# The opening of a two-layer adaLN kernel: four input transfers, matrix loads issued by ScalarE, the first modulation ahead of the first norm's variances, weight turning between two norms, late weight preparation on GpSimd

### What does this kernel compute?

```python
shifts, scales, gates = split(silu(c) @ wmod, 6)          # per layer; c is 2 x 128, wmod 128 x 768
h = layernorm(x) * (1 + scale) + shift                    # first norm of a half layer
# layer 0, attention half
h = h + causal_grouped_conv(layernorm(h), conv_w)         # kernel 4, 4 groups
n = layernorm(h); q, k, v = n @ Wq.T, n @ Wk.T, n @ Wv.T
h = h + v * cumsum(k * cumsum(q) / n_seen) / n_seen       # pooled attention
h = h + gelu(layernorm(h) @ Wb.T) @ Wu.T
x = x + shifted_gate * h                                  # gate's size is at least 0.25
# layer 0, feed-forward half: depthwise and pointwise conv, top 2 of 8 experts, small MLP
# layer 1, attention half: 32 query heads, 16 key/value heads of 64, ALiBi, causal softmax
# layer 1, feed-forward half: top 2 of 8 experts (router w_r1, w_r2), two refinement steps
```

### What does the change do?

The input comes in four transfers, each with its own semaphore, and the first chunk is turned when its own has landed. The weight matrices are issued from ScalarE's queue after GpSimd's first clear; SyncE issues the input, the two condition vectors (two strided transfers of 4-byte elements), the first modulation matrix, the raw conv weights, and then the vectors' rows and the rest. GpSimd waits for the conv weights alone. The Silu of the condition vectors is ScalarE's first computation, and the first layer's modulation (six small matmuls, twelve in the trace, as each float32 one runs in two passes) stands between the centering and the variances of the first norm. Of the seven groups of weights four are turned after the first norm's variances and three after the second norm's centering; two of the seven copies out of PSUM move to ScalarE. The second layer's modulation, the gates' shift, the reciprocals of the counts (in three parts), the conv taps and small constants move behind. The preparation of the last half layer's weights (halving, splitting a bias matrix into three bfloat16 parts) moves from VectorE after the last norm to GpSimd after the loads, and TensorE's router waits for the loads alone.

```diff
            ("L1_ffn_b_h1", 1), ("L1_ffn_expert_b1", 4), ("L1_ffn_b_s1", 1), ("L1_ffn_b_s2", 3),
-           ("L1_ffn_b_f1", 2), ("L1_ffn_b_f2", 1), ("L1_ffn_integration_weight", 1), ("L1_ffn_mu", 1),
-           ("L0_c", 2), ("L1_c", 2)]
+           ("L1_ffn_b_f1", 2), ("L1_ffn_b_f2", 1), ("L1_ffn_integration_weight", 1), ("L1_ffn_mu", 1)]
 REPEATED = {"L1_ffn_b_h1": 4, "L1_ffn_b_s1": 2}
...
     b2f = take(3 * P)
+    b2b = take(3 * P // 2).bitcast(BF16)
     assert top[0] <= NT * KV_HEADS * HEAD
-    b2b = take(3 * P // 2).bitcast(BF16)
     masks = take(E, N // 4).bitcast(mybir.dt.uint8)
...
-    first_loads = [
+    weight_loads = [
         (wr[:, W_Q, :], a["L0_attn_Wq"]), (wr[:, W_K, :], a["L0_attn_Wk"]), (wr[:, W_V, :], a["L0_attn_Wv"]),
...
         (wr[:, W_FFUP, 0:32], a["L0_ffn_ff_up_w"]),
-        (conv_raw, a["L0_attn_conv_w"].rearrange("o i k -> o (i k)")),
-        (wmod[:, 0, :], a["L0_wmod"]), (wmod[:, 1, :], a["L1_wmod"]),
+    ]
+    cond_loads = [(small[:, 36 + 2 * layer:38 + 2 * layer], a[f"L{layer}_c"].rearrange("b p -> p b")) for layer in range(2)]
+    row_loads = []
+    last_loads = [
+        (wmod[:, 1, :], a["L1_wmod"]),
         (small[:, 0:3], a["L0_ffn_dw_kernel"].rearrange("p o k -> p (o k)")),
...
         for k in range(REPEATED.get(name, 1)):
-            first_loads.append((wr[r:r + n, W_VEC, k * m:(k + 1) * m], flat.rearrange("(n m) -> n m", n=n)))
+            row_loads.append((wr[r:r + n, W_VEC, k * m:(k + 1) * m], flat.rearrange("(n m) -> n m", n=n)))
...
     def _(sp):
-        sp.dma_start(x_tok, x_dram).then_inc(sem("x_loaded"), 16)
+        for c in range(NC):
+            sp.dma_start(x_tok[:, 4 * c:4 * c + 4, :], x_dram[:, 4 * c:4 * c + 4, :]).then_inc(sem(f"x_loaded{c}"), 16)
+        for dst, src in cond_loads:
+            sp.dma_start(dst, src, allow_slow_non_contiguous=True).then_inc(sem("cond_loaded"), 16)
+        sp.dma_start(wmod[:, 0, :], a["L0_wmod"]).then_inc(sem("wmod0_loaded"), 16)
+        sp.dma_start(conv_raw, a["L0_attn_conv_w"].rearrange("o i k -> o (i k)")).then_inc(sem("conv_loaded"), 16)
         sp.wait_ge(sem("rows_cleared"), 1)
-        for dst, src in first_loads:
-            sp.dma_start(dst, src).then_inc(sem("weights_loaded"), 16)
+        for dst, src in row_loads:
+            sp.dma_start(dst, src).then_inc(sem("rows_loaded"), 16)
+        for dst, src in last_loads:
+            sp.dma_start(dst, src).then_inc(sem("last_loaded"), 16)
...
-        pool.wait_ge(sem("weights_loaded"), 16 * len(first_loads))
+        pool.wait_ge(sem("conv_loaded"), 16)
         for gr in range(4):
...
         g.memset(b2f, 0.0).then_inc(sem("late_cleared"), 1)
+        pool.wait_ge(sem("late_loaded"), 16 * len(late_loads))
+        link(g.tensor_scalar(s2, s2, 0.5, 1.0, ALU.mult, ALU.mult))
+        link(g.tensor_scalar(h2w, h2[:, 0:1].broadcast_to([P, P]), 0.25, 1.0, ALU.mult, ALU.mult))
+        link(g.tensor_copy(b2b, b2f))
+        for k in (32, 64):
+            link(g.tensor_tensor(b2f[k:k + 32, :], b2f[k:k + 32, :], b2b[k:k + 32, :], ALU.subtract))
+            link(g.tensor_copy(b2b[k:k + 32, :], b2f[k:k + 32, :]))
+        link(g.tensor_tensor(b2f[64:96, :], b2f[64:96, :], b2b[64:96, :], ALU.subtract))
+        link(g.tensor_copy(b2b[64:96, :], b2f[64:96, :]))
+        g.sem_inc(sem("late_ready"), 1)
         pool.wait_ge(sem("attn1_added"), NC)
...
         LOG_EXP = "natural_log_exp_and_others"
+        tables("silu_and_others")
+        act.wait_ge(sem("rows_cleared"), 1)
+        for dst, src in weight_loads:
+            act.dma_start(dst, src).then_inc(sem("weights_loaded"), 16)
+        act.wait_ge(sem("cond_loaded"), 32)
+        A(small[:, 32:36], small[:, 36:40], ACT.Silu).then_inc(sem("c_silu"), 1)
         tables(LOG_EXP)
         norm(0)
-        tables("silu_and_others")
+        for w in (0, 2):
+            act.wait_ge(sem("w_turned"), w + 1)
+            A(wt[:, 4 * w:4 * w + 4, :], bank[4 + w].rearrange("p (s f) -> p s f", s=4), ACT.Copy).then_inc(sem("w_copied_act"), 1)
+        norm(1)
         act.wait_ge(sem("cols_ready"), 1)
-        for layer in range(2):
-            o = ci[f"L{layer}_c"]
-            last = A(small[:, 32 + 2 * layer:34 + 2 * layer], col[:, o:o + 2], ACT.Silu)
-        last.then_inc(sem("c_silu"), 1)
-        A(small[:, 5:6], small[:, 4:5], ACT.Tanh, scale=0.5).then_inc(sem("shared_w"), 1)
-        tables(LOG_EXP)
-        for n in range(1, 4):
+        for n in range(2, 4):
             norm(n)
         tables("gelu_and_others")
+        act.wait_ge(sem("last_loaded"), 16 * len(last_loads))
+        A(small[:, 5:6], small[:, 4:5], ACT.Tanh, scale=0.5).then_inc(sem("shared_w"), 1)
...
             V.tensor_copy(ch(X, c), bank[c]).then_inc(sem("x_in"), 1)
-        dve.wait_ge(sem("counts_ready"), 1)
-        link(V.reciprocal(recip, recip))
-        for w in range(W_SLOTS // 4):
+        dve.wait_ge(sem("mod_done"), 1)
+        after(V.tensor_copy(mod[:, 0, :, :], bank[7][:, 0:12].rearrange("p (k b) -> p k b", k=6)), "mod_read", 1)
+        for k in (CA, CB):
+            link(V.tensor_scalar(mod[:, 0, k, :], mod[:, 0, k, :], 1.0, None, ALU.add))
+        norm_tail(0)
+
+        def copy_weights(w, count):
             dve.wait_ge(sem("w_turned"), w + 1)
-            after(V.tensor_copy(wt[:, 4 * w:4 * w + 4, :], bank[4 + w % 4].rearrange("p (s f) -> p s f", s=4)), "w_copied", w + 1)
+            after(V.tensor_copy(wt[:, 4 * w:4 * w + 4, :], bank[4 + w % 4].rearrange("p (s f) -> p s f", s=4)), "w_copied_dve", count)
+
+        for count, w in enumerate((1, 3, 4, 5, 6)):
+            copy_weights(w, count + 1)
         after(V.tensor_copy(col[:, :], wt[:, W_VEC, :]), "cols_ready", 1)
-        dve.wait_ge(sem("mod_done"), 1)
-        link(V.tensor_copy(mod[:, :, :, :], bank[5][:, 0:24].rearrange("p (l k b) -> p l k b", l=2, k=6)))
-        after(V.tensor_tensor(small[:, 6:7], bank[5][:, 24:25], vec("L0_ffn_pw_b"), ALU.add), "mod_read", 1)
-        for layer in range(2):
-            for k in (CA, CB):
-                link(V.tensor_scalar(mod[:, layer, k, :], mod[:, layer, k, :], 1.0, None, ALU.add))
-        norm_tail(0)
-        for k in range(3):
-            link(V.tensor_scalar(pw_taps[:, k, :], wt[:, W_PW, :], small[:, k:k + 1], None, ALU.mult))
-        for layer in range(2):
+        norm_tail(1)
+
+        def shift_gates(layer):
             for k in (GA, GB_):
...
                 link(V.tensor_tensor(mod[:, layer, k, :], small[:, 40:42], small[:, 42:44], ALU.mult))
-        dve.wait_ge(sem("shared_w"), 1)
-        link(V.tensor_scalar(small[:, 5:6], small[:, 5:6], 0.5, 0.5, ALU.mult, ALU.add))
-        V.tensor_scalar(halves[:, 0:3], col[:, ci["L1_ffn_b_s2"]:ci["L1_ffn_b_s2"] + 3], 0.5, None, ALU.mult)
-        link(V.tensor_scalar(halves[:, 3:4], small[:, 3:4], 0.5, None, ALU.mult))
-        link(V.tensor_scalar(small[:, 7:8], small[:, 5:6], -1.0, 1.0, ALU.mult, ALU.add))
-        norm_tail(1)
+
+        dve.wait_ge(sem("mod_done"), 2)
+        V.tensor_tensor(small[:, 6:7], bank[4][:, 12:13], vec("L0_ffn_pw_b"), ALU.add)
+        after(V.tensor_copy(mod[:, 1, :, :], bank[4][:, 0:12].rearrange("p (k b) -> p k b", k=6)), "mod_read", 2)
+        for k in (CA, CB):
+            link(V.tensor_scalar(mod[:, 1, k, :], mod[:, 1, k, :], 1.0, None, ALU.add))
+        shift_gates(0)
+        shift_gates(1)
+        dve.wait_ge(sem("counts_ready"), 1)
         for c in range(NC):
...
             V.scalar_tensor_tensor(ch(H0, c), bank[c], vec("L0_attn_conv_b"), ch(H0, c), ALU.add, ALU.add).then_inc(sem("conv_added"), 1)
+            if c < 3:
+                part = recip[:, (0, 342, 683, S)[c]:(0, 342, 683, S)[c + 1]]
+                link(V.reciprocal(part, part))
         norm_tail(2)
...
         norm_tail(3)
+        dve.wait_ge(sem("last_loaded"), 16 * len(last_loads))
+        for k in range(3):
+            link(V.tensor_scalar(pw_taps[:, k, :], wt[:, W_PW, :], small[:, k:k + 1], None, ALU.mult))
+        V.tensor_scalar(halves[:, 0:3], col[:, ci["L1_ffn_b_s2"]:ci["L1_ffn_b_s2"] + 3], 0.5, None, ALU.mult)
+        link(V.tensor_scalar(halves[:, 3:4], small[:, 3:4], 0.5, None, ALU.mult))
+        dve.wait_ge(sem("shared_w"), 1)
+        link(V.tensor_scalar(small[:, 5:6], small[:, 5:6], 0.5, 0.5, ALU.mult, ALU.add))
+        link(V.tensor_scalar(small[:, 7:8], small[:, 5:6], -1.0, 1.0, ALU.mult, ALU.add))
         for c in range(NC):
...
-        dve.wait_ge(sem("late_loaded"), 16 * len(late_loads))
-        link(V.tensor_scalar(s2, s2, 0.5, None, ALU.mult))
-        link(V.tensor_scalar(h2w, h2[:, 0:1].broadcast_to([P, P]), 0.25, None, ALU.mult))
-
-        link(V.tensor_copy(b2b, b2f))
-        for k in (32, 64):
-            link(V.tensor_tensor(b2f[k:k + 32, :], b2f[k:k + 32, :], b2b[k:k + 32, :], ALU.subtract))
-            link(V.tensor_copy(b2b[k:k + 32, :], b2f[k:k + 32, :]))
-        link(V.tensor_tensor(b2f[64:96, :], b2f[64:96, :], b2b[64:96, :], ALU.subtract))
```

(79 more changed lines are left out.)

### What did one profiled run look like?

The page is one execution under the profiler, slowest core; times in us unless marked ns, Lnnn a source line. Parts: engine busy times, 40 slices in busy tenths (PEclk is TensorE's granted clock), DMA queues, the critical chain, the costliest instruction groups (busy, mean ns, idle before and its releaser), DMA issues.

```text
span 1750.9 us, 26174 instructions
## 1 busy us (share of the span) xinstructions
PE 1625.1 (93%) x7190; PEld 884.2 (50%) x7190; DVE 1124.6 (64%) x2690; ACT 990.5 (57%) x2063; POOL 432.4 (25%) x632
## 2 busy tenths in 40 slices
PE   5878886899999999999999999999999969999995
PEld 4334332565555555555555555555555535344442
DVE  4644843676677677667767767776776545665545
ACT  2344452566666666666666666666666545554442
POOL 2000000344333333433433443333334200000000
PEclk7989987899999999999999999999999989999997
DMA  2000000000000000000000000000000100000000
GB/s 82 0 1 1 0 13 12 4 7 18 11 6 16 10 6 10 16 6 10 14 9 10 6 16 10 6 16 10 6 10 13 47 1 1 0 0 1 1 0 24
DMA packets 53953, 18.99 MB, mean 11 GB/s; under 512 B 43308, under 2 KB 52888, under 8 KB 53912
## 3 DMA queue, kind: packets, MB, share of 16 engines
q1 hardware_dynamic: 53912, 18.49, 4.0%
HBM read 9.04 MB, written 1.05 MB: 6 GB/s over the span
## 4 chain that ended last, share of the span: by engine, by line
PE 84%; DVE 8%; ACT 4%; issue 1%; SPq 1%; DMA 0%; POOL 0%; DVEq 0%; ACTq 0%; POOLq 0%
PE bank L1169 17%; PE bank L1156 15%; PE scores_ps L1130 10%; PE scores_ps L1131 8%; PE bank L1119 7%; PE scores_ps L1260 4%; PE bank L1177 4%; PE bank L1236 3%; PE bank L1260 3%; PE scores_ps L1113 2%; PE scores_ps L1072 1%; ACT ot L533 1%; SPq L304 1%; PE scores_ps L992 1%; PE scores_ps L1044 1%
## 5 line engine op out<-in xcount | busy, mean ns | idle before, releaser
L401 POOL TENSOR_SCALAR AR<-AR,rowinv 128x640 f32<-128x640 f32 (+7 forms) x512 | 379.9, 746 | 686.6 <-DVE rowinv L832 673.8
L827 DVE CUSTOM_DVE_ANT_0 AR<-scores_ps,AR 128x640 f32<-128x640 f32 (+7 forms) x512 | 382.3, 751 | 174.0 <-PE scores_ps L1131 151.1
L519 ACT ACTIVATE AR<-AR,negmax 128x640 f32<-128x640 f32 (+7 forms) x512 | 391.0, 768 | 6.3 <-DVE negmax L827 6.1
L1156 PEld LDWEIGHTS bank<-consts,AR 128*128 128x128 f32 x2304 | 266.1, 141 | 166.2 <-issue 97.8
L1169 PE MATMUL bank<-AR,v_head 128*64 128x512 f32 (+3 forms) x1536 | 332.4, 511 | 0.0
L1156 PE MATMUL bank<-consts,AR 128*128 128x128 f32 x2304 | 320.0, 275 | 1.5 <-ACT AR L543 1.5
L543 ACT ACTIVATE AR<-bank 128x512 f32<-128x512 f32 (+3 forms) x384 | 187.8, 489 | 222.6 <-PE bank L1156 218.4
L857 DVE COPY AR<-bank 128x512 f32<-128x512 f32 (+3 forms) x384 | 211.8, 552 | 83.1 <-PE bank L1156 76.2
L1130 PE MATMUL scores_ps<-k_hi,qA 128*128 128x512 f32 (+3 forms) x384 | 157.4, 410 | 3.4 <-DVE negmax L827 2.0
L1130 PEld LDWEIGHTS scores_ps<-k_hi,qA 128*128 128x128 f32 x384 | 72.2, 188 | 174.5 <-issue 104.1
L1130 PE MATMUL scores_ps<-k_hi,qB 128*128 128x512 f32 (+3 forms) x384 | 136.9, 356 | 0.0
(11 more groups left out here) (258 smaller groups left out, 2049.5 us busy)
## 6 DMA issues: line engine op xcount, KB each, us to landing
v_head<-AR SPq DMA_DIRECT2D x32, 256.0 KB, 2.9
wq<-in_L_attn_W_qkv SPq DMA_DIRECT2D x16, 64.0 KB, 1.8
wk<-in_L_attn_W_qkv SPq DMA_DIRECT2D x32, 32.0 KB, 1.7
wo<-in_L_attn_W_out SPq DMA_DIRECT2D x16, 64.0 KB, 1.7
out<-AR SPq DMA_DIRECT2D x4, 256.0 KB, 2.9
AR<-in_L_wmod SPq DMA_DIRECT2D x2, 384.0 KB
AR<-in_L_ffn_expert_w SPq DMA_DIRECT2D x1, 768.0 KB
AR<-in_L_ffn_expert_w SPq DMA_DIRECT2D x1, 512.0 KB
```

What stands on the lines that cost most here:

```text
L401: g.tensor_scalar(probs[c][j][h], probs[c][j][h], rowinv[:, 8 * c + i:8 * c + i + 1], 1.0, ALU.mult, ALU.mult).then_inc(sem("probs_ready"), 1)
L519: A(probs[c][j][h], biased[i % 2][:, 0:width[c][j]], ACT.Exp, scale=-1.0, bias=negmax[:, 8 * c + i:8 * c + i + 1], accum_out=rowsum[:, 8 * ...
L827: V.tensor_tensor_reduce(out=biased[i % 2][:, 0:n], in0=sp_[:, 0:n], in1=bias_tab[h][:, S - n:S], scale=-HEAD ** -0.5, scalar=3e38, op0=AL ...
L1156: t = nc.tensor.transpose(bank[4 + h][:, j * P:(j + 1) * P], probs[c][j][h][:, s * P:(s + 1) * P], ident)
```

### How fast was the old version?

| quantity | value |
|---|---|
| median of three runs (lowest to highest) | 1753.47 us (1753.41 to 1756.07) |
| the profiled execution's own time | 1752.73 us |
| its span in the profile | 1750.9 us |
| busy TensorE (matmul) | 1625.1 us, 93% |
| busy VectorE | 1124.6 us, 64% |
| busy ScalarE | 990.5 us, 57% |
| busy GpSimd | 432.4 us, 25% |
| chain that ended last | TensorE 84%, VectorE 8%, ScalarE 4%, issue 1%, SyncE queue 1% |
| granted TensorE clock, mean | 0.961 |

### Did it help?

The kernel now needs 1.6% less time.

| | before | after |
|---|---|---|
| median of 4 runs each (lowest to highest) | 1753.81 us (1753.41 to 1756.07) | 1726.74 us (1723.88 to 1728.43) |
| ratio of the times, with its 95% interval | | 0.9841 (0.9824 to 0.9859) |
| span of the profiled execution | 1750.9 us | 1726.2 us |
| busy TensorE, VectorE, ScalarE, GpSimd | 1625.1, 1124.6, 990.5, 432.4 us | 1619.5, 1120.4, 990.0, 438.5 us |
| granted TensorE clock, mean | 0.961 | 0.967 |

A forecast was written before the change was run, and what follows sets the result against it. It took the opening as bound by order, not by any engine. Gains of 19.5 us there and about 5 us at the last half layer made 24.5 us, giving 1729, rounded up to 1730 us, between 1724 and 1740.

The forecast's parts named there:

- Start of the first norm's variances: Opening: with twelve modulation matmuls of about 2.5 us ahead, the variances start at about 16.5 us instead of 14.89.
- Loads of the condition vectors and first modulation matrix in by 14 us: Opening: these early loads, standing behind the input, were estimated as landed by about 14 us.
- The rival that 4-byte transfers would hold the modulation back: Opening: slow 4-byte condition transfers delay modulation and everything behind by some us; likelier than the slower loop, no separate chance.
- From first scaling to conv 13 us: Opening: 11.65 us before becomes about 13, as the second norm waits some 4 us for banks still holding weights.
- Opening, 19.5 us predicted: Kernel start to conv: first scaling near 18.5 us, conv near 31.5 instead of 51.04 us, 19.5 us gained.
- The reciprocals between the conv's additions cost nothing: VectorE during the conv: room beside a conv of 14.01 us lets the reciprocals run there at no cost.
- The heads' loop keeps its pace: Loop of heads, some 1,270 us: taken as untouched, so both gains reach the end.
- The way to a slower kernel through a slower loop: Loop of heads: pace 2.5% slower after its changed start, ending at 1760 us; 0.02 for any slower result.
- Late part, the router's matmuls without the wait for the preparation: Last half layer: router matmuls start as the norm's chunks come, the last ending about 5 us sooner.
- GpSimd had room: Last half layer: GpSimd had been idle for 20.39 us before the router's matmuls; no cost was given for using it.

### Why was the prediction right in the sum, and off in its terms?

The main cause of the 27 us is that two waits left the path. The larger is the opening's serial chain: before, the first norm's scaling stood idle from the variances until 39.39 us, behind all loads, all 28 turned matrices, seven copies, the Silu and 24 modulation matmuls. Put ahead of the variances, the modulation is done with 1.40 us, and the first scaling comes at 19.78 us; the conv starts 17.9 us sooner, at 33.18 instead of 51.04 us. It is the order of the work that does this, with early transfers of their own for the condition vectors, the first modulation matrix and the conv weights; the four input transfers and the second issuing engine do not. With the new order and those early transfers, but the input in one transfer and all matrices issued by SyncE, the conv started at 31.64 us and the time was 0.9843 of before (1724.79 beside 1752.46 us). With the order of before, and the input in four, the matrices issued by ScalarE and the conv weights early, it started at 45.17 us and the time was 0.9979 (1748.77 us).

A part of these 17.9 us is TensorE's clock, which the prediction did not name. Before, behind 6.79 us of idle TensorE, the granted clock read 0.50 to 0.61 from 25.28 us to the end of the second centering. From the first of the 28 turns to the last of their copies it took 6.7 us there, and 5.8 us at a granted clock of 1.00 with the new transfers in the order of before; the 24 modulation matmuls took 5.02 us, and twelve take 1.40 in the changed kernel; the second centering took 6.54 and takes 3.60. All three stood in the serial chain, so by these rows some 6 us of it were the lower clock (an estimate; no run took the clock apart from the order).

The second wait is the late weights' preparation, which stood between the last norm and the router: with it put back on VectorE alone the kernel took 1736.33 us, 0.9901 of before, against 0.9841 for the whole change.

- *Start of the first norm's variances, predicted 16.5 us; measured 17.19.* The sum did not follow from its terms: 14.89 us of before and 2.5 us of modulation make 17.4, and the prediction gives no reason for the 0.9 us less. The modulation was priced from the 24 matmuls of before, which took 5.02 us in a stretch with a granted clock of 0.53; at a granted clock of 1.00 twelve took 1.40 us. Against that, the centering ahead of it took 5.61 us instead of 4.59, from the same start (10.48 and 10.47 us): its matmuls took 984 ns by the median where they took 593 before. The prediction had no term for this. With the input in one transfer and all matrices issued by SyncE, the input was used from 7.30 us without a pause, and the centering took 3.81 us. The pauses in which TensorE waited for later quarters of the input (1.76 and 0.70 us in the changed kernel, the last quarter used from 9.57 us) are a possible cause but not a shown one: the order of before with pauses of 0.93 and 0.92 us had a centering of 4.75 us and its variances at 14.35 us, half a microsecond sooner than before.
- *Loads of the condition vectors and first modulation matrix in by 14 us.* The Silu ran at 10.16 us, and the modulation began directly behind the centering. The rival that 4-byte transfers would hold the modulation back did not come about. The input's last quarter was used from 9.57 us with them, and from 8.85 us in the order of before without them; whether they cost that was not shown.
- *From first scaling to conv 13 us, predicted as 11.65 us of before with a 4 us wait of the second norm for banks.* Measured 13.4 us, but the number is luck. The two terms make 15.65 us, not 13, and no such wait came: TensorE stood idle for only 0.58 us in this stretch, for ScalarE. What lengthened it was work ahead on TensorE: the second centering started 2.1 us later after the first scaling, behind 16 turns, and the way from the variances to the conv grew by 1.2 us, with the second modulation of 1.40 us in it. What shortened it was the clock: the centering took 3.60 instead of 6.54 us, so that even with twelve turns behind it the variances came 1.5 us sooner after its start.
- *Opening, 19.5 us predicted, 17.9 us measured.* This term was mis-sized, by the first scaling at 19.78 instead of 18.5 us (1.3 us) and by 0.4 us behind it.
- *The reciprocals between the conv's additions cost nothing.* This step failed, by little: the third ran until 49.19 us, two microseconds after the conv's end at 47.17, and held the next norm back by some 0.5 us.
- *The heads' loop keeps its pace.* The first and the last output projection are 1067.7 us apart before and 1067.8 after. The way to a slower kernel through a slower loop did not open.
- *Late part, the router's matmuls without the wait for the preparation, 5 us predicted.* This term was too small. From the heads' last output projection to the last half layer's first controls it is 7.1 us less in the profiles (57.4 to 50.3), and some 10 us by the two ratios with the late weights prepared by GpSimd or by VectorE. Part of it is a gain that the prediction did not price, and its size depends on a clock that is not steady: before, the centering of the last norm took 3.70 us; with the late weights back on VectorE the same instructions took 5.40 us, at a granted clock of 0.68, and the stage 59.6 us. The changed kernel met that clock in the centering as well (5.28 us at 0.69), and still was faster, by 9.3 us in the stage: its router matmuls do not stand behind 7.7 us of idle TensorE any more and took 592 ns by the median, against 783 ns before and 981 ns with the late weights back on VectorE.
- *GpSimd had room.* It had (idle for 20.39 us before), but the work there was not free: the four additions of the attention result to X took 3.59 us instead of 2.74 beside it. With GpSimd starting only after them they took 2.74 us, and the last norm's scalings then took up to 1.52 us instead of 0.55, so the first controls came at the same distance, 50.3 us.

The two sizing errors have opposite signs, 1.6 us too much and 2 us or more too little, and so the sum of 24.5 us met the 24.7 us of the profiled spans by luck. The direction and the two waits that left the path were right. The medians say 27.1 us (24.7 to 30.9 by the interval). What makes the four executions of the changed kernel differ by 4.5 us was not shown; a clock that falls at another place of the last half layer from run to run would fit, but there is only one trace of each kernel.

### What carries over to other kernels?

When a stage waits for a small product (here a 128 x 12 modulation), ask what that product itself needs, and put it directly behind that; the large loads and turns that shared its semaphore or its place in the program can fill waits of later stages. Price a move with the clock that the new place will have: the same small matmuls cost 0.21 us each at half clock and 0.12 at full. Splitting the first transfer and issuing the next ones from a second engine can bring its last part later: the consumer started on the first quarter at 3.95 us here, but had the last one 2.3 us later than with one transfer. With the order of before the norm's variances still started 0.5 us sooner by it; in the new order they started 1.5 us later (17.19 against 15.64 us). Measure it in the kernel in which it is to stand.

### What did the runs show of the hardware?

- With loads issued from two engines the last of them came sooner and the input later. Before, GpSimd's wait for all loads ended at 23.41 us; with the new transfers in the order of before, TensorE's wait for them ended at 20.07 us. But with the input in four and the matrices issued by ScalarE at the same time, the input's last quarter was used from 8.85 us there and from 9.57 us in the changed kernel; in one transfer, with everything else behind it on SyncE, the whole input from 7.03 us before and from 7.30 us in the new order. Which of the two differences, the four parts or the second engine, counts more was not told apart. The Trainium skill, DMA: Bandwidth & Descriptors, section "Issuing engines are not separate DMA queues", says that transfers run on the same 16 DMA engines and interleave whoever started them; an input that comes later beside the matrices agrees with this.
- VectorE and GpSimd hinder each other. An addition with both large inputs in SBUF took 0.746 us alone and 0.740 to 1.353 beside GpSimd, and GpSimd's 32 x 384 subtraction 1.25 instead of 0.86 us; with GpSimd's work delayed, a scaling with one large input went from 0.55 to 1.52. The Trainium skill, SBUF — State Buffer, section "Who interferes with whom", describes one port pair for which the two contend, for two SBUF inputs as for some one-input operations; the trace agrees in that.
- In the opening the granted clock reads 1.00 throughout (from 3.9 to 47.2 us in the changed kernel), and yet a centering matmul took up to 1062 ns there at first and 592 ns later, its weight load 338 and 190. In the kernel before, the same eight matmuls took 592 to 1062 ns at the same reading. At the start of these traces durations were the surer sign.
- The clock falls in one execution and not in another, on the same instructions. The centering of the last norm ran behind 1.57 us of idle TensorE in all six kernels traced. It took 3.70 us at a granted clock of 1.00 in two of them (before, and with GpSimd's work delayed), 4.16 us at 1.00 beside slowed additions in one (the new order with the input in one transfer and all matrices from SyncE), and 5.28 to 5.40 us at 0.68 to 0.69 in three (the changed kernel, the one with the late weights back on VectorE, and the new transfers in the order of before); 1.00 is 2.4 GHz, and the averages mix it with 1.2 GHz. The Trainium skill, TensorE: Matmul & The Clock Gate, section "What's actually happening", calls it run-variable how many matmuls of one kernel run at the lower clock after its start; the rows here show a difference from one execution to another in the middle of a kernel as well. No run here shows what decides it.
